# Attention and experts on one core: heads' outputs turned on VectorE, gate in column quarters, whole halves of queries and keys

### What is the reference?

```python
h = table[tokens] + bias                                   # 16 x 1024 x 256
qkv = layernorm(h) @ w_qkv.T + b_qkv                       # 16 heads of 16
attn = softmax(q @ k.T * 16 ** -0.5)
h = h + (attn @ v).reshape(B, 1024, 256) @ w_out.T + b_out
xf = layernorm(h).reshape(16384, 256)
vals, sel = top_k(sigmoid(xf @ gate_w.T), 2)
weights = vals / (vals.sum(-1) + 1e-6)
# each expert takes its first 2560 tokens, in order of token
padded = zeros.at[slot].set(repeat(xf, 2))
out = gelu(padded @ w1[e]) @ w2[e]                         # 256 -> 512 -> 256
h = h + sum over the two of out[slot] * weight
```

### Which lines change?

VectorE turns `o_ps` itself, in 32 by 32 blocks, straight from PSUM (`o_block`), takes the reciprocals of the sums from there, and GpSimd does the multiplication into `o_n`, which now has a layout by blocks. A second turn in blocks on VectorE (`BACK_AT`) puts `o_n` into `turned`, four times a sequence; the weights' rows and columns are put in a matching order on the host side. The pieces `o_turn` and `on_turn` of TensorE and the copies of ScalarE that served them are gone. The gate is four column quarters of 256 tokens each with 32 padded weight columns, then a copy by ScalarE and two transposes. A half of a group's queries and keys is one piece of TensorE. The table of steps is laid out anew, GpSimd's normalisations are spread one to a step, and GpSimd writes the second weight in place of VectorE.

```diff
@@ -45,24 +45,25 @@
 QK_AT = (0, 32, 64, 98)
-OT_AT = (8, 40, 72, 106)
-ON_AT = (10, 12, 14, 16)
-V_AT = ((18, 22, 42, 44), (78, 80, 82, 110))
-X_AT = (46, 48, 50, 54)
-OUT_AT = (26, 28, 30, 58, 60, 62, 74, 76)
-X2_AT = (86, 90, 92, 94)
-GATE_AT, RANK_AT = 96, 108
-OT0_AT, MAX_AT = 20, 24
+OUT_AT = (8, 10, 14, 16, 20, 22, 26, 28)
+V_AT = ((40, 42, 46, 48), (106, 110, 114, 118))
+X_AT = (52, 54, 58, 60)
+X2_AT = (72, 74, 78, 80)
+GATE_AT, RANK_AT = (82, 84), 96
+MAX_AT = 24
 EMB_AT = 15
-STAT1_AT = 18
-LN1_AT, LN2_AT = 27, 80
-HOLD_AT, BASE_AT = 92, 95
-O_AT = (18, 2)
-SEND_AT = (114, 126)
+STAT1_AT = 34
+LN1_AT, LN2_AT = 43, 33
+HOLD_AT, BASE_AT = 56, 60
+SEND_AT = (107, 118)
+HEADS_AT = (18, 2)
+BACK_AT = ((0, 0, 104, 0), (0, 1, 108, 0), (1, 0, 121, 0), (1, 1, 6, 1))
@@ -74,18 +75,16 @@
     for g in range(G):
-        for i in range(4):
-            put(QK_AT[g] + 2 * i, "qk", g + 2, i)
-        put(OT_AT[g], "o_turn", g - 1, 1)
-        put(g * STEPS + OT0_AT, "o_turn", g, 0)
+        for i in range(2):
+            put(QK_AT[g] + 4 * i + 2, "qk", g + 2, i)
         put(g * STEPS + MAX_AT, "max_turn", g + 1, 0)
-        put(ON_AT[g], "on_turn", -4, g)
         put(X_AT[g], "x_turn", 4, g)
             put(OUT_AT[2 * g + i], "out", -4, 2 * g + i)
-    put(GATE_AT, "gate", -4, 0)
+    for i in range(2):
+        put(GATE_AT[i], "gate", -4, i)
     put(RANK_AT, "rank", -4, 0)
...
+                                wait(pool, sent, (w - 1) * 16 * 2 * NT)
+                            normalise(h2, mv2, rstd2, xn2, rstd2_s, xn2_s, w - 1, n)
+                        for at, lu, half in ((HEADS_AT[0], g, 0), (HEADS_AT[1], g - 1, 1)):
+                            if o == at + 1 and here(flags, lu):
+                                u, gb, b = w * G + lu, lu % G, w + lu // G
+                                wait(pool, rsum_s, u * 2 + half + 1)
+                                wait(pool, onT_s, (b - 1) * 4 + gb // 2 * 2 + half + 1)
+                                pool.tensor_tensor(o_n[:, gb // 2, 16 * half:16 * half + 16, HD * (gb % 2):HD * (gb % 2) + HD],
+                                                   o_block[:, half, :, 0:HD], rsum[:, half, :].unsqueeze(2).broadcast_to((P, 16, HD)),
+                                                   ALU.mult).then_inc(on_s, 1)
                         if t in SEND_AT and prv:
@@ -414,6 +429,8 @@
                             else:
+                                wait(pool, sent, (w * 2 - 1) * (16 * NT))
+                                pool.tensor_copy(xn2[:, :, C + 1], weight2[:, :, 1]).then_inc(second_s, 1)
                                 wait(pool, second_s, w)
...
@@ -465,22 +479,21 @@
                     elif name == "gate":
-                        act.wait_ge(gate_mm, b + 1)
-                        wait(act, route, b * ROUTE1)
-                        act.activation(gate_e[:, :, :].rearrange("p n e -> p (n e)"), m_ps[:, 0:NT * E_], ACT.Exp,
-                                       scale=-1.0).then_inc(gate_s, 1)
+                        if part == 0:
+                            act.wait_ge(gate_mm, b + 1)
+                            wait(act, gate_turn, b)
+                            act.activation(gate_t[:, :], m_ps[:, 0:2 * P], ACT.Copy).then_inc(gate_t_s, 1)
+                        else:
+                            act.wait_ge(gate_turn, b + 1)
+                            wait(act, route, b * ROUTE1)
+                            act.activation(gate_e[:, :, :].rearrange("p (i n) e -> p i n e", n=2),
+                                           m_ps[:, 0:2 * P].rearrange("p (n i e) -> p i n e", n=2, i=4)[:, :, :, 0:E_], ACT.Exp,
+                                           scale=-1.0).then_inc(gate_s, 1)
                         g, o = t // STEPS, t % STEPS
-                        for at, lu, nh in ((O_AT[0], g, 0), (O_AT[1], g - 1, 1)):
-                            if o == at and here(flags, lu):
-                                u = w * G + lu
-                                act.wait_ge(av_s, u * NT * 2 + nh * NT + NT)
-                                wait(act, o_turn, (u - 1) * 2 + nh + 1)
-                                act.activation(oT[:, nh, :], o_ps[:, :], ACT.Copy).then_inc(oT_s, 1)
                         empty_small(t, w, flags)
@@ -588,16 +601,7 @@
                     u, b, gb = w * G + lu, w + lu // G, lu % G
-                    if name == "o_turn":
-                        dve.wait_ge(o_turn, u * 2 + part + 1)
-                        heads = m_ps[:, :].rearrange("p (n h d) -> p n h d", n=4, h=HG)
-                        sums = rsum[:, part, :].rearrange("p (n h) -> p n h", n=4)
-                        then(dve.reciprocal(sums, heads[:, :, :, HD]), rsum_s, u * 2 + part + 1)
-                        if gb == 0:
-                            wait(dve, on_turn, b * 4)
-                        dst = o_n[:, 4 * part:4 * part + 4, 64 * gb:64 * gb + 64].rearrange("p n (h d) -> p n h d", h=HG)
-                        dve.tensor_tensor(dst, heads[:, :, :, 0:HD], sums.unsqueeze(3).broadcast_to((P, 4, HG, HD)), ALU.mult).then_inc(on_s, 1)
-                    elif name == "out":
+                    if name == "out":
                         dve.wait_ge(out_mm, b * NT + part + 1)
@@ -611,6 +615,12 @@
                         empty_small(t, w, flags)
+                        for at, of, half in ((HEADS_AT[0], g, 0), (HEADS_AT[1], g - 1, 1)):
+                            if o == at and here(flags, of):
+                                u = w * G + of
+                                dve.wait_ge(av_s, u * NT * 2 + half * NT + NT)
+                                wait(dve, on_s, (u - 1) * 2 + half + 1)
+                                dve.transpose(o_block[:, half, :, :].rearrange("p q d -> p (q d)"), o_ps[:, :]).then_inc(o_block_s, 1)
                         if here(flags, lu):
@@ -628,6 +638,18 @@
                                 dve.tensor_tensor(neg_part[:, 0:PAIR, 1, :], by_row, neg_part[:, 0:PAIR, 0, :].bitcast(F32), ALU.subtract).then_inc(neg_s, 1)
+                        for at, of, half in ((HEADS_AT[0], g, 0), (HEADS_AT[1], g - 1, 1)):
+                            if o == at and here(flags, of):
+                                u = w * G + of
+                                dve.wait_ge(o_block_s, u * 2 + half + 1)
+                                dve.reciprocal(rsum[:, half, :], o_block[:, half, :, HD]).then_inc(rsum_s, 1)
+                        for pair, half, at, later in BACK_AT:
+                            if t == at and (prv if later else cur):
+                                b = w - later
+                                dve.wait_ge(on_s, (b * G + 2 * pair + 1) * 2 + half + 1)
+                                wait(dve, gate_mm, b)
+                                dve.transpose(turned[:, pair, 512 * half:512 * half + 512],
+                                              o_n[:, pair, 16 * half:16 * half + 16, :].rearrange("p q d -> p (q d)")).then_inc(onT_s, 1)
                         if prv and (t - 3 in OUT_AT or t == OUT_AT[-1] + 4):
...
@@ -682,19 +701,12 @@
                     u, b, gb = w * G + lu, w + lu // G, lu % G
-                    if name == "o_turn":
-                        pe.wait_ge(oT_s, u * 2 + part + 1)
-                        for n in range(4):
-                            last = pe.transpose(m_ps[:, n * P:(n + 1) * P], oT[:, part, n * P:(n + 1) * P], ident[:, :])
-                        last.then_inc(o_turn, 1)
-                    elif name == "qk":
-                        half, c = part // 2, part % 2
-                        if c == 0:
-                            pe.wait_ge(xT_s, b * 4 + 2 * half + 2)
-                        last = pe.matmul(m_ps[:, :], wqk[:, c, gb, :], xnT[:, c, 512 * half:512 * half + 512],
-                                         start=(c == 0), stop=(c == CC - 1))
-                        if c == CC - 1:
-                            last.then_inc(qk_s, 1)
+                    if name == "qk":
+                        pe.wait_ge(xT_s, b * 4 + 2 * part + 2)
+                        for c in range(CC):
+                            last = pe.matmul(m_ps[:, :], wqk[:, c, gb, :], xnT[:, c, 512 * part:512 * part + 512],
+                                             start=(c == 0), stop=(c == CC - 1))
+                        last.then_inc(qk_s, 1)
                     elif name == "v":
...
@@ -716,18 +725,25 @@
                     elif name == "out":
-                        pe.wait_ge(onT_s, b * 4 + part // 2 + 1)
+                        pe.wait_ge(onT_s, b * 4 + 3 + part // 4)
                         for c in range(CC):
                     elif name == "gate":
-                        pe.wait_ge(x2T_s, b * 4 + 4)
-                        for n in range(NT):
+                        if part == 0:
+                            pe.wait_ge(x2T_s, b * 4 + 4)
                             for c in range(CC):
```

(97 more changed lines are left out.)

### What does the profiler show before the change?

One profiled execution on the slowest core, in us unless ns is written; L12 is line 12 of the kernel. 1 busy time (PEld: TensorE's weight loads), 2 busy tenths in 40 slices (PEclk: granted clock), 3 DMA queues, 4 the chain that ended last, 5 costly groups with the idle time before them and its releaser, 6 DMA issues. The chain is left out here.

```text
span 4581.2 us, 72740 instructions
## 1 busy us (share of the span) xinstructions
PE 4359.6 (95%) x26836; PEld 2267.6 (49%) x26836; DVE 3464.0 (76%) x6763; ACT 2978.7 (65%) x5602; POOL 1588.8 (35%) x1208
## 2 busy tenths in 40 slices
PE   5999999999999999999999999999997699999998
PEld 2334333434343334434343433333333699999997
DVE  5888888898888888888888888888882355555453
ACT  0677777777777777777777777777773344444443
POOL 2211433242323324233424232332311355555555
PEclk7999999999999999999999999999996899999999
DMA  2777323232322223322223222223310365555554
GB/s 49 170 165 158 65 39 57 38 51 43 45 39 38 39 43 51 43 39 38 38 38 51 39 39 39 38 41 44 44 25 10 89 105 108 96 108 104 109 105 67
DMA packets 223986, 291.65 MB, mean 64 GB/s; under 512 B 36880, under 2 KB 189200, under 8 KB 223632
## 3 DMA queue, kind: packets, MB, share of 16 engines
q1 hardware_dynamic: 159120, 222.84, 26.5%
q0 software_dynamic: 64512, 64.16, 10.2%
HBM read 77.22 MB, written 135.33 MB: 46 GB/s over the span
## 5 line engine op out<-in xcount | busy, mean ns | idle before, releaser
L621 DVE TENSOR_REDUCE half_max<-s_ps 128x1 f32<-128x512 f32 x4096 | 2599.0, 683 | 448.7 <-PE s_ps L763 440.3
L491 ACT ACTIVATE probs<-s_ps 128x512 f32<-128x512 f32 x4096 | 2215.4, 598 | 716.2 <-PE s_ps L770 694.3
L763 PE MATMUL s_ps<-k_stack,q_stack 48*128 48x512 f32 x4096 | 1576.9, 462 | 98.1 <-DVE half_max L621 84.0
L770 PE MATMUL s_ps<-q_stack,k_stack 50*128 50x512 f32 x4096 | 1559.2, 457 | 5.4 <-ACT probs L491 5.4
L770 PEld LDWEIGHTS s_ps<-q_stack,k_stack 50*128 50x128 f32 x4096 | 656.2, 187 | 1204.0 <-ACT probs L491 929.2
L791 PE MATMUL o_ps<-probs,v_sb 128*32 128x512 f32 x8192 | 1112.7, 616 | 0.0
L763 PEld LDWEIGHTS s_ps<-k_stack,q_stack 48*128 48x128 f32 x4096 | 647.3, 189 | 233.2 <-DVE half_max L621 215.9
L887 POOL DMA_INDIRECT out_rows<-y,token_of x320 | 522.2, 1632 | 472.3 <-DVE y L967 247.5
L377 POOL TENSOR_TENSOR qk_part<-qk_full,qk_part 128x512 fp32r<-128x512 f32 x128 | 163.9, 1281 | 1371.9 <-ACT qk_part L446 1371.5
L932 ACT ACTIVATE hid_full<-hid_ps 128x512 f32<-128x512 f32 x320 | 191.6, 599 | 543.4 <-PE hid_ps L1007 543.4
L1019 PE MATMUL y_ps<-w,hid 128*128 128x256 f32 x3840 | 479.5, 285 | 0.0
(11 more groups left out here) (105 smaller groups left out, 2996.5 us busy)
## 6 DMA issues: line engine op xcount, KB each, us to landing
q_stack<-qk_part SPq DMA_DIRECT2D x384, 128.0 KB, 6.1
k_stack<-qk_part SPq DMA_DIRECT2D x384, 128.0 KB, 6.8
slot_rows<-empty SPq DMA_DIRECT2D x80, 516.0 KB, 9.4
rows<-slot_rows SPq DMA_DIRECT2D x80, 516.0 KB, 4.4
out_rows<-h SPq DMA_DIRECT2D x16, 1024.0 KB, 10.1
w_raw<-in_w SPq DMA_DIRECT2D x32, 512.0 KB, 5.7
out_rows<-y,token_of POOLq DMA_INDIRECT x320, 3.8
slot_rows<-xn,slot_at POOLq DMA_INDIRECT x256
```

The lines of the kernel that those rows point to most:

```text
L491: act.activation(probs[(t // 2) % 2][:, 2 * hp + i, :], s2_ps[:, ((w * WIN + t) * 2 + i) % RING, :], ACT.Exp, scale=HD ** -0.5).then_inc(e ...
L621: dve.tensor_reduce(half_max[:, at, step % 2:step % 2 + 1], s1_ps[:, (u * SC + step * 2 + i) % RING, :], AX.X, ALU.max).then_inc(s1_max, 1)
L763: pe.matmul(s1_ps[:, block % RING, :], q_stack[gb][at:at + KQ, pair * N + n * P:pair * N + n * P + P], k_stack[gb][at:at + KQ, cols:cols + ...
L770: pe.matmul(s2_ps[:, block % RING, :], k_stack[g][at:at + KS, hp * N + mt * P:hp * N + mt * P + P], q_stack[g][at:at + KS, cols:cols + 512 ...
```

### What were the times without the change?

| | before |
|---|---|
| median of 3 runs | 4591.06 us (4576.48 to 4602.28) |
| profiled execution | 4582.94 us, span 4581.2 us |
| TensorE matmul busy | 4359.6 us (95%) |
| VectorE busy | 3464.0 us (76%) |
| ScalarE busy | 2978.7 us (65%) |
| GpSimd busy | 1588.8 us (35%) |
| granted TensorE clock, mean | 0.965 |

### What was expected?

TensorE was taken to bound attention: 10.3 us a sequence off it, less 4 us given back in steps without small work and 1 us of VectorE's new work, left about 5, times sixteen 80; 4511 us, between 4440 and 4575.

### What happened to the run time?

Change in run time: +0.33%.

The changed kernel takes 4603.82 us (median of 10, 4593.88 to 4611.43) against 4590.69 us before (10, 4575.73 to 4602.28): a ratio of 1.0033, with a 95% interval of 1.0018 to 1.0048. The gain of 80 us that was forecast isn't there; the kernel is slower by 13 us.

What follows compares the result with a forecast made beforehand.

Steps and rivals of the forecast that it cites:

- The gain of 80 us: Attention stage: about 5 us less per sequence, times sixteen; faster by over 0.5% at a chance of 0.78.
- its strongest scenario: Head transposes: VectorE falls behind in bursts, TensorE stalls eight to twelve times 0.7 us, GpSimd's queue delays heads; about 4630 us.
- The slower kernel that it did allow for: VectorE, with about 189 us of work per sequence, falls behind at each head transpose; slower at a chance of 0.08.
- The gate, mis-sized: Gate on TensorE: most of its 3.9 us a sequence goes; column quarters and two transposes should leave about 1.5.
- The joined piece, missed: Attention's even steps: 25 of 64 left without small work instead of 6; no other cost named.
- VectorE's four reductions pace a pair of steps without small work: Steps without small work: with only three score buffers VectorE sets the pace, four reductions taking 2.54 us.
- the 2.33 us forecast for TensorE alone: Two steps of scores and products take TensorE 2.33 us where no small work lies between.
- the 19 pairs left empty: Even steps newly without small work: 19 times 0.21, 4 us per sequence given back.
- removing turns from TensorE: TensorE in attention: loses 48 transposes at 0.164 us per sequence, 7.9 us.
- The cost of the turns on VectorE: VectorE per sequence: eight transposes out of PSUM, four out of SBUF, about 0.64 us each, +7.6 us.

### Why was the prediction wrong?

**Main cause.** The change moved GpSimd's additions in time, and one of them, 4.52 us long, came to lie over a cast of VectorE that takes 0.18 us alone. Once in each of 15 sequences that cast was held for 4.24 us, until the addition had ended; TensorE, three score banks ahead at most, stood for 3.84 us, and from that stop, or from up to 0.6 us behind it, its clock was at half (1.2 GHz) for 3.4 to 13.7 us. With the addition moved 11 steps later in GpSimd's order and nothing else changed, the kernel took 4486.6 us instead of 4603.8: the collision cost 117 us. That is more than the whole gain forecast (80 us), and without it the kernel is 2.4% faster than before, inside the range given (4440 to 4575). That it lies there is partly luck: the gate gave 3.5 us a sequence that were not forecast, and the pairs of steps left without small work took some 4 us more than forecast, as told below.

**The step that failed.** The prediction priced the work that went to VectorE and GpSimd, and called GpSimd's queue a matter of late heads in its strongest scenario. It took no account of when GpSimd's long instructions run beside VectorE's short ones, so the wait of VectorE for GpSimd stood in it at nothing. The diff showed it: the normalisations and the two `base` instructions got new places, one behind the other, and GpSimd, which waits for no step, ran through them as fast as their inputs allowed, to step 53 where the last score reduction of a group and its cast stand. The slower kernel that it did allow for, at a chance of 0.08, was one in which VectorE has too much work and stalls at each turn of the heads; with the addition moved VectorE does the same work, and the kernel takes 4486.6 us. The old trace had the same effect in small: of two equal comparisons of VectorE (`hot`) one took 0.28 us and the other 1.17 us in each sequence, under GpSimd's subtraction of 1.28 us. The second line below has the two together:

```profile
2405.93 1.28 POOL L377 TENSOR_TENSOR qk_part<-qk_full,qk_part 128x512 fp32r<-128x512 f32 x1 [5.50 <-ACT qk_part L446]
2406.19 1.37 DVE L548 TENSOR_TENSOR hot<-expert_iota,sel 128x128 f32<-128x128 f32 x2
```

The Trainium skill has such a rule, in SBUF — State Buffer, under "Who interferes with whom": a VectorE copy or cast in a two-port mode contends with GpSimd for a shared port pair, and so does a VectorE instruction with two inputs in SBUF when GpSimd's reads SBUF; whoever is issued second blocks until the other's instruction is over, while a reduction never contends. By that rule the subtraction behind the cast is at risk, the cast too if it runs in such a mode (which no run here shows), and a reduction isn't. The traces agree: with the cast turned into a reduction, the reduction took 0.19 us and the subtraction behind it 4.03 us, and the kernel was no faster (4614.7 us). One row doesn't fit, and there the measurement decides: before the change the same cast began 0.54 to 0.64 us into one of GpSimd's normalisations of 1.22 us, in 14 sequences of 14, and still took 0.18 us.

**The gate, mis-sized.** The forecast took 2.4 us a sequence, the difference in busy time. With the narrow gate put back in the kernel that is free of the collision, the time rose by 108 us: 5.9 us in each of 14 sequences and 27 us in the last. Thirty-two passes of 16 columns kept TensorE busy for 4.16 us without a gap, and the granted clock was 0.50 in the 11 us after. The 2.4 us was right as busy time (3.9 us before; the new products take 1.07 us and their two transposes 0.4), so by difference the other 3.5 of the 5.9 us came with the slow clock. The kernel before paid for it too, for a shorter time: in each sequence its clock was at half for 3.4 to 10.2 us after the gate, 5.8 on average, against 6.8 to 13.7 us, 11.2 on average, with the gate put back.

**The joined piece, missed.** The forecast had it as free but for more empty steps. Undone in the kernel without the collision, it gave 37 us: 3.0 us in each of 14 sequences, less 9 us in the last. Two pairs of steps with a piece each take 3.39 + 3.39 us; joined, 4.25 + 2.74. That is 0.2 us for each of six halves. Where VectorE has routing work in the same steps (98 to 105), the pairs left without a piece take 3.4 us all the same and those with the joined piece 4.6 and 4.3, against 3.7 and 3.4 with a piece to each pair, 1.7 us for the two halves: it looks as if a piece in every pair covers VectorE's extra work and a joined one leaves it bare.

Part of that extra work is a second wait for GpSimd. A one-input instruction of the routing (`token`) takes 0.16 us before the change and 1.05 us after it, in each sequence, in the very pair that takes 4.6 us; it begins 0.26 us into GpSimd's subtraction of 1.28 us and ends with it. The first line is before, the second after:

```profile
L582 DVE TENSOR_SCALAR token<-token x14: 157/159/160, 515.2 to 3270.1; 128x8 f32<-128x8 f32 x14
L595 DVE TENSOR_SCALAR token<-token x14: 1043/1048/1052, 511.3 to 3283.1; 128x8 f32<-128x8 f32 x14
```

With two pieces to a half it is held for less, 0.78 us in all. No run takes this wait away, so how much of the 3.0 us it makes stays open.

**What held, and a size that didn't.** That VectorE's four reductions pace a pair of steps without small work was right, but its size was too small: such pairs take 2.7 us, where 2.54 was forecast, and those with four transposes on TensorE 2.9. The 2.54 came from 692.6 us over 1090 reductions, a busy time that leaves out what overlaps; one reduction takes 0.68 us on average, and four of them make the 2.7. Against the 2.33 us forecast for TensorE alone, the 19 pairs left empty then give back about 8 us a sequence instead of 4, what the joined pieces cost among them. By its own sum the forecast is then 1.5 us a sequence and not 5. Without the collision a sequence became 6.0 us shorter (211.7 to 205.7), and 3.5 of that is the gate's clock. So removing turns from TensorE is worth little: 32 transposes put back, 84 us of busy time in all, cost 27 us. The cost of the turns on VectorE (0.70 us each, 0.64 forecast) was about right.

**What is left over.** The sequence went from 211.7 to 213.2 us, +1.5, of which the collision is +7.5, the gate -5.9 and the joined piece +3.0, if the parts simply add up; that leaves -3.1 for the heads' turns with the rest of the new table. This last was not run alone, so it is a remainder and not a measurement, and since the clock was at half for a shorter time before the change than where the narrow gate was put back, that gate may have cost less than 5.9 us there, and the remainder be larger. The two profiled executions differ by 16.5 us (the medians by 13): from its first to its last scores attention takes 22 us longer, it starts 8 us later (no run says why), the stretch from the last scores to the first expert is 11 us shorter and the experts take 2.5 us less.

### What carries over to other kernels?

When work is moved between engines or reordered, lay GpSimd's long elementwise instructions over VectorE's casts, copies and two-input instructions in time; an overlap can cost the length of the longer one, though neither count nor busy time of either changes much. Look for it by the maximum of an instruction's duration, not its median: 4278 against 182 ns here. And price a TensorE piece by the steps it stands in: where another engine sets the pace taking it out gives little (0.2 us here for four transposes that last 0.66), and where its products are narrow it can cost more than it lasts, through the clock behind it.

### What did the runs show of the hardware?

- Not every overlap holds. Before the change the cast began 0.54 to 0.64 us into one of GpSimd's normalisations (tensor with two scalars, 1.22 us) in 14 sequences of 14 and took 0.18 us; after the change it began 0.29 us into a two-tensor addition of 4.52 us and was held to its end, in 15 sequences of 15. A one-input instruction on 8 numbers a partition took 1.05 us under a two-tensor subtraction of 1.28 us, and 0.16 us without it. Block transposes of VectorE out of PSUM ran under GpSimd's two-tensor instructions at their usual 0.71 us.
- TensorE can lose the full clock with no gap in its work: in the kernel with the narrow gate put back the clock fell before the 32 products of 16 columns had ended (4.16 us of them in the sequence shown), and stayed at half for 6.8 to 13.7 us. With a real stop of 3.84 us the clock was at half for 3.4 to 13.7 us.
- With the collision and the narrow gate gone, the clock stayed full through the attention stage from 400 to 3300 us, and the spread of the time was 5 us (4 runs) where it had been 18 us (10 runs).
